# Input products of an LSTM computed for two steps at once in PSUM tiles of their own and copied through a mask, with one gate sum moved to GpSimd

### What does this kernel compute?

```python
def reference(x, cond_1024, L0_cond_Wx, L0_cond_Wh, L0_cond_b):   # x (16, 512, 512), h0 = cond_1024 (16, 512)
    xW = jnp.einsum('ntd,dg->ntg', x, Wx) + b                      # Wx, Wh (512, 2048)
    def step(carry, xw_t):
        prev_h, prev_c = carry
        a = xw_t + prev_h @ Wh
        i = sigmoid(a[:, :H]); f = sigmoid(a[:, H:2*H]); o = sigmoid(a[:, 2*H:3*H]); g = tanh(a[:, 3*H:])
        next_c = f * prev_c + i * g
        next_h = o * tanh(next_c)
        return (next_h, next_c), next_h
    _, hs = scan(step, (h0, zeros), xW over t)
    return x + hs
```

### What does the change do?

- x is laid out by pairs of steps, so that one weight load of x_halves holds 32 columns: 16 sequences of two steps. The input products of a pair go to a PSUM bank x_acc, 512 columns at once (both groups). Three products are kept for each feature tile: high x with high w, low x with high w, high x with low w; low x with low w is left out.
- ScalarE places the bias in x_acc once in two steps, and in each step copies x_acc to acc with a per-row factor (step_mask) that is 1 for the 16 rows of the step and 0 for the other 16.
- Half of the input products of a pair are issued after each step's recurrent products, one pair ahead.
- GpSimd adds the output gate of group 0 in place of the two last column groups of VectorE's L458, and output_gate(0) stands ahead of new_cell(0) on VectorE.
- The work on the x of the next chunk is moved to other steps of the chunk, the products x_sums among it (from step 8 to 6 of a chunk), and ScalarE's two register loads go from the end of step 14 to step 11.

```diff
-        acc = [[psum(f"acc{p}{n}", [128, 512], F32) for n in range(NG)] for p in range(2)]
-        wx_sums = psum("wx_sums", [128, 512], F32)
+        acc = [psum(f"acc{p}", [128, NG, 512], F32) for p in range(2)]
+        x_acc = [psum(f"x_acc{i}", [128, NG, GL], F32) for i in range(2)]
+        wx_sums = acc[1][:, 1, 0:4]
...
+            for t in range(T):
+                pool.wait_ge(turned_ready, NG * t + 1)
+                pool.tensor_tensor(preact[0][:, 6:8], turned[0][:, 6:8, 0, :], turned[0][:, 6:8, 1, :], ALU.add)\
+                    .then_inc(o_preact_ready[0], 1)
...
-            def place_bias(t):
-                for n in range(NG):
-                    act.activation(acc[t % 2][n][:, 0:GL], b_rows[:, n], ACT.Copy, scale=b_scale[t // CHUNK % 2])\
-                        .then_inc(bias_placed, 1)
+            def place_bias(pair):
+                act.activation(x_acc[pair % 2][:], b_rows[:], ACT.Copy, scale=b_scale[2 * pair // CHUNK % 2]).then_inc(bias_placed, 1)
+
+            def fill(t):
+                act.activation(acc[t % 2][:, :, 0:GL], x_acc[t // 2 % 2][:], ACT.Copy, scale=step_mask[:, t % 2:t % 2 + 1])\
+                    .then_inc(acc_filled, 1)
...
+                if t % 2 == 1 and t + 3 < T:
+                    act.wait_ge(acc_filled, t + 1)
+                    place_bias((t + 3) // 2)
                 if t + 1 < T:
-                    place_bias(t + 1)
+                    if t % 2 == 1:
+                        act.wait_ge(x_summed, (t + 1) // 2 + 1)
+                    fill(t + 1)
...
-            def input_part(slot, par, n):
-                for c in range(C):
-                    for w in (w_high["wx"], w_low["wx"]):
+            def input_part(pair, of):
+                for c in of:
+                    for half, w in ((0, w_high["wx"]), (1, w_high["wx"]), (0, w_low["wx"])):
                         for j in range(Q):
-                            pe.matmul(acc[par][n][32 * j:32 * j + 32, 0:GL], x_halves[:, slot, c], w[:, c, n * Q + j],
-                                      start=False, stop=False, skip_group_check=True)
+                            last = pe.matmul(x_acc[pair % 2][32 * j:32 * j + 32], x_halves[:, pair % (CHUNK // 2), c, half],
+                                             w[:, c].rearrange("p (n q) g -> p q n g", q=Q)[:, j],
+                                             start=False, stop=False, skip_group_check=True)
+                return last
...
+            pe.wait_ge(bias_placed, 1)
+            input_part(0, (0, 1, 2, 3)).then_inc(x_summed, 1)
+            pe.wait_ge(bias_placed, 2)
+            input_part(1, (0, 1))
+            pe.wait_ge(acc_filled, 1)
             pe.wait_ge(h_ready, NG)
...
                 if t + 1 < T:
-                    if at + 1 == CHUNK:
-                        pe.wait_ge(x_ready, (t + 1) // QUARTER + 1)
-                    for n in range(NG):
-                        pe.wait_ge(bias_placed, NG * (t + 1) + n + 1)
-                        input_part((t + 1) % CHUNK, 1 - par, n)
-                if at == 8 and chunk + 1 < CHUNKS:
+                    pair = (t + 3) // 2
+                    if 2 * pair >= T:
+                        pe.wait_ge(acc_filled, t + 2)
+                    elif t % 2 == 1:
+                        if at == 13:
+                            pe.wait_ge(x_ready, QUARTERS * (chunk + 1) + 1)
+                        pe.wait_ge(bias_placed, pair + 1)
+                        input_part(pair, (0,))
+                        pe.wait_ge(acc_filled, t + 2)
+                        input_part(pair, (1,))
+                    else:
+                        input_part(pair, (2,))
+                        pe.wait_ge(acc_filled, t + 2)
+                        input_part(pair, (3,)).then_inc(x_summed, 1)
+                if at == 6 and chunk + 1 < CHUNKS:
...
                 turn(0)
-                add_all(0)
+                add_three(0)
                 turn(1)
                 gate_products(0)
                 add_three(1)
+                output_gate(0)
                 new_cell(0)
-                output_gate(0)
                 add_last(1)
```

More of the change, by code:

```diff
@@ L29, in lstm_kernel @@
     GL = 256
-    assert P == 128 and T % CHUNK == 0 and CHUNKS >= 2 and x.shape[1] == T
+    assert P == 128 and T % CHUNK == 0 and CHUNKS >= 2 and x.shape[1] == T // 2
     with ExitStack() as ctx:
@@ L71, in lstm_kernel @@
         inverses = [sb(f"inverses{i}", [128, 4], I32) for i in range(2)]
-        x_ring = [sb(f"x_ring{i}", [128, CHUNK, F], F32) for i in range(2)]
-        x_halves = sb("x_halves", [128, CHUNK, C, 2, B], F16)
+        x_ring = [sb(f"x_ring{i}", [128, CHUNK // 2, 2 * F], F32) for i in range(2)]
+        x_halves = sb("x_halves", [128, CHUNK // 2, C, 2, 2 * B], F16)
+        step_mask = sb("step_mask", [128, 2], F32)
         out_ring = [sb(f"out_ring{i}", [128, HALF, F], F32) for i in range(2)]
@@ L116, in lstm_kernel @@
         bias_placed = sem("bias_placed")
+        x_summed = sem("x_summed")
+        acc_filled = sem("acc_filled")
+        mask_cleared = sem("mask_cleared")
+        mask_ready = sem("mask_ready")
         acc_ready = sem("acc_ready")
@@ L120, in lstm_kernel @@
         gates_ready = sem("gates_ready")
-        o_preact_ready = sem("o_preact_ready")
+        o_preact_ready = [sem(f"o_preact_ready{n}") for n in range(NG)]
         o_ready = sem("o_ready")
@@ L136, in _ @@
                 sp.dma_start(w32["wx"][:, c, 0:Q], wx[:, c, 0:Q]).then_inc(w_loaded["wx"][c], 16)
-            sp.dma_start(x_ring[0][:], x[:, 0:CHUNK, :]).then_inc(x_loaded[0], 16)
+            sp.dma_start(x_ring[0][:], x[:, 0:CHUNK // 2, :]).then_inc(x_loaded[0], 16)
             for c in range(C):
                 sp.dma_start(w32["wh"][:, c, 0:Q], wh[:, c, 0:Q]).then_inc(w_loaded["wh"][c], 16)
-            sp.dma_start(x_ring[1][:], x[:, CHUNK:2 * CHUNK, :]).then_inc(x_loaded[1], 16)
+            sp.dma_start(x_ring[1][:], x[:, CHUNK // 2:CHUNK, :]).then_inc(x_loaded[1], 16)
             for first in range(0, T, QUARTER):
@@ L147, in _ @@
                 if chunk + 2 < CHUNKS:
-                    sp.dma_start(x_ring[chunk % 2][:, at:at + QUARTER], x[:, first + 2 * CHUNK:first + 2 * CHUNK + QUARTER, :])\
+                    ahead = first // 2 + CHUNK
+                    sp.dma_start(x_ring[chunk % 2][:, at // 2:at // 2 + QUARTER // 2], x[:, ahead:ahead + QUARTER // 2, :])\
                         .then_inc(x_loaded[chunk % 2], 16)
@@ L162, in _ @@
                 pool.memset(out_ring[half][:], 0.0).then_inc(out_free[half], 1)
+            for parity in range(2):
+                pool.memset(step_mask[:, parity:parity + 1], parity).then_inc(mask_cleared, 1)
+            pool.wait_ge(mask_cleared, 2)
+            for j in range(Q):
+                for parity in range(2):
+                    pool.memset(step_mask[32 * j:32 * j + B, parity:parity + 1], 1 - parity).then_inc(mask_ready, 1)
+            pool.wait_ge(mask_ready, 2 * Q)
+            for half in range(2):
+                pool.wait_ge(out_free[half], 1)
+            for t in range(T):
+                pool.wait_ge(turned_ready, NG * t + 1)
+                pool.tensor_tensor(preact[0][:, 6:8], turned[0][:, 6:8, 0, :], turned[0][:, 6:8, 1, :], ALU.add)\
+                    .then_inc(o_preact_ready[0], 1)
         @block.scalar
@@ L181, in high_of_x @@
             def high_of_x(chunk, q):
-                steps = slice(QUARTER * q, QUARTER * q + QUARTER)
-                act.activation(x_halves[:, steps, :, 0, :], x_ring[chunk % 2][:, steps, :].rearrange("p t (c b) -> p t c b", b=B),
+                two = slice(QUARTER // 2 * q, QUARTER // 2 * (q + 1))
+                act.activation(x_halves[:, two, :, 0, :], x_ring[chunk % 2][:, two, :].rearrange("p t (c b) -> p t c b", b=2 * B),
                                ACT.Copy, scale=scales[chunk % 2][:, 0:1]).then_inc(x_high_ready, 1)
@@ L198, in _ @@
             act.reg_load(b_scale[0], scales[0][0:1, 3:4].bitcast(I32))
-            def place_bias(t):
-                for n in range(NG):
-                    act.activation(acc[t % 2][n][:, 0:GL], b_rows[:, n], ACT.Copy, scale=b_scale[t // CHUNK % 2])\
-                        .then_inc(bias_placed, 1)
+            def place_bias(pair):
[3 more added lines that the diff above has]
+                    .then_inc(acc_filled, 1)
             act.wait_ge(b_ready, 1)
-            act.wait_ge(acc_opened, 2 * NG)
+            act.wait_ge(acc_opened, 2 * NG + 2)
             place_bias(0)
+            place_bias(1)
+            act.wait_ge(mask_ready, 2 * Q)
+            act.wait_ge(x_summed, 1)
+            fill(0)
             for t in range(T):
@@ L219, in last_gate @@
                 def last_gate(n):
-                    if n == 1:
-                        act.wait_ge(o_preact_ready, t + 1)
+                    act.wait_ge(o_preact_ready[n], t + 1)
                     act.activation(gates[par][n][:, 4, :], preact[n][:, 6:8].rearrange("p c b -> p (c b)"), ACT.Tanh,
```

(77 more changed lines are left out.)

### What did one profiled run look like?

One profiled execution on the slowest core, in us unless ns is written; L12 is line 12 of the kernel. 1 busy time (PEld: TensorE's weight loads), 2 busy tenths in 40 slices (PEclk: granted clock), 3 DMA queues, 4 the chain that ended last, 5 costly groups with the idle time before them and its releaser, 6 DMA issues.

```text
span 1929.7 us, 145599 instructions
## 1 busy us (share of the span) xinstructions
PE 1878.0 (97%) x65588; PEld 1621.7 (84%) x65588; DVE 1819.2 (94%) x9739; ACT 991.1 (51%) x4241; POOL 2.6 (0%) x14
## 2 busy tenths in 40 slices
PE   1999999999999999999999999999999999999998
PEld 1888888888888888888888888888888888888887
DVE  8999999999999999999999999999999999999998
ACT  4455554555554555555555545555555555555554
POOL 0000000000000000000000000000000000000000
PEclk9999999999999999999999999999999999999999
DMA  5000000000000000000000000000000000000000
GB/s 202 15 27 21 22 27 21 21 24 24 21 22 27 21 21 27 22 21 21 27 21 22 27 21 21 23 25 21 22 27 21 21 24 24 22 21 27 18 13 15
DMA packets 39216, 51.56 MB, mean 27 GB/s; under 512 B 4416, under 2 KB 36160, under 8 KB 38592
## 3 DMA queue, kind: packets, MB, share of 16 engines
q1 hardware_dynamic: 37152, 37.77, 6.0%
q10 hardware_dynamic: 1440, 4.49, 0.6%
HBM read 25.46 MB, written 16.78 MB: 22 GB/s over the span
## 4 chain that ended last, share of the span: by engine, by line
PE 90%; DVE 7%; ACT 1%; DMA 1%; issue 0%; ACTq 0%; DVEq 0%
PE acc L261 44%; PE acc L267 23%; PE acc L273 23%; DVE turned L449 1%; DMA wh<-in_wh 1%; ACT x_halves L183 1%; DVE products L466 1%; DVE o_gate L471 0%; DVE preact L458 0%; DVE h_halves L491 0%; ACT acc L202 0%; DVE h_halves L482 0%; DVE wx_low L351 0%; DVE gates L476 0%; DVE wh_low L351 0%
## 5 line engine op out<-in xcount | busy, mean ns | idle before, releaser
L261 PE MATMUL acc<-wx_high,x_halves 128*32 128x256 f16 x16384 | 932.5, 273 | 5.2 <-ACT acc L202 1.8
L261 PE MATMUL acc<-wx_low,x_halves 128*32 128x256 f16 x16384 | 932.6, 273 | 0.6 <-issue 0.3
L273 PE MATMUL acc<-wh_high,h_halves 128*32 128x256 f16 x16384 | 724.7, 275 | 0.0
L267 PE MATMUL acc<-wh_low,h_halves 128*32 128x256 f16 x16384 | 720.9, 274 | 2.4 <-DVE wh_low L351 2.4
L216 ACT ACTIVATE gates<-preact 128x96 f32<-128x96 f32 x1024 | 289.3, 283 | 769.2 <-DVE preact L458 594.0
L449 DVE STREAM_TRANSPOSE turned<-acc 128x256 f32<-128x256 f32 x1024 | 457.0, 446 | 62.3 <-PE acc L273 56.3
L267 PEld LDWEIGHTS acc<-wh_low,h_halves 128*32 128x32 f16 x16384 | 389.8, 96 | 96.5 <-DVE h_halves L482 79.8
L261 PEld LDWEIGHTS acc<-wx_high,x_halves 128*32 128x32 f16 x16384 | 442.9, 97 | 24.8 <-ACT acc L202 11.4
L273 PEld LDWEIGHTS acc<-wh_high,h_halves 128*32 128x32 f16 x16384 | 354.7, 96 | 123.4
L261 PEld LDWEIGHTS acc<-wx_low,x_halves 128*32 128x32 f16 x16384 | 442.9, 97 | 12.3 <-issue 2.3
L202 ACT ACTIVATE acc<-b_rows 128x256 f32<-128x256 f32 x1024 | 345.3, 369 | 0.9 <-issue 0.3
(11 more groups left out here) (62 smaller groups left out, 390.3 us busy)
## 6 DMA issues: line engine op xcount, KB each, us to landing
out<-out_ring SPq DMA_DIRECT2D x128, 128.0 KB, 1.7
x_ring<-in_x SPq DMA_DIRECT2D x120, 128.0 KB, 2.2
wx<-in_wx ACTq DMA_DIRECT2D x4, 512.0 KB, 8.1
wx<-in_wx SPq DMA_DIRECT2D x4, 512.0 KB, 8.1
wh<-in_wh SPq DMA_DIRECT2D x4, 512.0 KB, 16.8
wh<-in_wh ACTq DMA_DIRECT2D x4, 512.0 KB, 17.2
x_ring<-in_x SPq DMA_DIRECT2D x2, 512.0 KB, 16.9
b_rows<-in_b ACTq DMA_DIRECT2D x1, 256.0 KB, 21.5
```

The lines of the kernel that those rows point to most:

```text
L261: pe.matmul(acc[par][n][32 * j:32 * j + 32, 0:GL], x_halves[:, slot, c], w[:, c, n * Q + j], start=False, stop=False, skip_group_check=True)
L267: pe.matmul(acc[par][n][32 * j:32 * j + 32, 0:GL], h_halves[1 - par][:, c, 0:2], w_low["wh"][:, c, n * Q + j], start=False, stop=False, sk ...
L273: last = pe.matmul(acc[par][n][32 * j:32 * j + 32, 0:GL], h_halves[1 - par][:, c, 1:3], w_high["wh"][:, c, n * Q + j], start=False, stop=c ...
```

### How fast was the old version?

| what | value |
|---|---|
| measured time, median of 3 (lowest to highest) | 1928.33 us (1927.99 to 1928.96) |
| profiled execution: its own time / its span | 1931.45 us / 1929.7 us |
| TensorE (PE) busy, granted clock | 1878.0 us (97%), 0.999 |
| VectorE (DVE) busy | 1819.2 us (94%) |
| ScalarE (ACT) busy | 991.1 us (51%) |
| GpSimd (POOL) busy | 2.6 us |
| DVE L458, sum of all gates of group 0 (128 columns), mean | 292 ns |
| DVE L453, sum of three gates of group 1 (96 columns), mean | 253 ns |
| ACT L202, bias of one group (256 columns), mean | 369 ns |
| first input product; four products in the four strips there, start to start | at 42.81 us; 0.21 us |
| last stretch of recurrent products of step 0 starts | at 50.77 us |

### What was expected?

The prediction took the loop through VectorE, 3.65 us a step, as the bound, with TensorE close at 3.5 us or more. Forecast: 1928.3 - 8 (bias waits) - 2.5 (x_sums) + 2 (set-up) = 1920 us, range 1903 to 1938 us.

### What happened to the run time?

About level: a run takes 0.21% less time than it did.

The changed kernel takes 1925.24 us (20 runs, 1925.08 to 1925.56), the kernel before 1929.32 us (20 runs, 1927.99 to 1931.76): a ratio of 0.9979 with a 95% interval of 0.9972 to 0.9985, so 4.1 us less. The forecast was 1920 us. The two profiled spans differ by more, 1929.7 against 1923.5 us, because the profiled execution of the kernel before was itself 2.1 us above the median of its 20 runs.

The account below looks back on a forecast made before the run.

Parts of the forecast that it names:

- a mis-sized recovery: TensorE's backlog: the change recovers what it adds, 8 us of waits for the bias and 2.5 us for the x_sums product.
- the x_sums product: TensorE's queue, once a chunk: its delay to the step goes away, some 2.5 us in all.
- The loop unmoved: Loop through VectorE, first transpose to next: it alone asks for 3.65 us a step, so TensorE's saving mostly becomes idle time.
- the pair: VectorE: smaller sum saves 0.04 us a step, output_gate(0) ahead of new_cell(0) delays the cell about 0.15 us; counted as nothing.
- the waits for the bias: TensorE waiting for ScalarE's bias: 11.4 us in 30 places, of which perhaps 8 us reached the end and is recovered.
- Set-up: Before the recurrence: products of one and a half pairs at half clock stand ahead of it, about 2 us longer.
- ScalarE's wider copies: ScalarE, each step: the wider copies fit its idle time, so no term in the sum.
- A longer loop: Reordered cell or GpSimd beside VectorE adds 0.04 us a step, 20 us, giving 1940 us; slower by over 0.2%: chance 0.22.

### Why was the prediction off: right loop, a mis-sized recovery?

**Main cause of the outcome.** The change took TensorE's input part from 16 fours of 256 columns a step to 6 of 512, and the time fell only from 1929.3 to 1925.2 us, since a step is set by the loop from VectorE's first transpose through ScalarE and back through the recurrent products, 3.65 us with either input part. The chain of the profile gave TensorE 90% of the kernel before, but with all its products in place and only VectorE's first sum made smaller, most steps fell to 3.61 us. After the change TensorE waits 0.38 us a step for VectorE. With two thirds of the remaining input products left out, it waits 1.24 us and the ratio to the kernel before is still 0.9979. The 4 us gained come from two places of each chunk of 16 steps where TensorE's queue had been late: a wait for the bias (3.9 us) and the x_sums product (2.1 us), with 1.4 us lost in a third.

**The loop unmoved: right.** The prediction said that the loop alone asks for 3.65 us, and that GpSimd's share (0.04 us) and the order of the output gate cancel. They do: without GpSimd's sum and without the new order the changed kernel took 1924.5 us, the whole change 1925.2. The change with only the two lines back in their old order took 1906.4 us, a step of 3.61 us. GpSimd's sum and the new order with the old input products took 1930.7 us, no different from before; the same with the old order took 1919.8.

**How the order loses it.** The output gate of group 0 (output_gate(0)) takes 0.15 us of VectorE's queue ahead of the cell of group 0. That cell is what ScalarE's tanh waits for, and the tanh is what the high part of h waits for. The gate has time: in the old order it is computed while ScalarE is still busy with the gates of group 1. The changed kernel started its tanh at 1.77 us of the step, the one with the old order at 1.71, right behind the gates of group 1. The prediction had the 0.15 us right and the end of the tanh nearly so (2.00 us of the step against 1.95 before), and rightly counted nothing for the pair; what it did not price is the same sum without the new order, which was worth 19 us.

**The failed step: the waits for the bias.** The prediction took 11.4 us of waits in 30 places and let 8 us of them reach the end. They were worth 3.9 us: step 14 of each chunk fell from 3.773 to 3.648 us, 0.125 x 31. The 0.4 us of each stall is counted at TensorE's weight load; the first input product started only 0.27 us late, and TensorE's slack of about 0.16 us a step (an estimate: 3.65 us less 32 fours at 0.109 us) swallowed the larger part. With only the bias of that step placed ahead of ScalarE's wait, the kernel before fell from 1930.6 to 1927.7 us. The step time, not the wait in the profile's table of waits, was the row to price it by.

**Smaller terms.** The x_sums product cost 0.069 x 31 = 2.1 us for the 2.5 foreseen. The step that held it gave back 1.0 us more, which are pauses of TensorE in four chunks and not a price of that product. Set-up, put at 2 us more, came out 0.35 us shorter. The recurrent products of step 0 wait for the last weights, which are ready at about 50.7 us in both kernels; the kernel before waited 0.62 and 1.77 us there, and the added products fill those waits down to 0.59 us. Behind the 1.77 us the granted clock was at its lower level (0.50) and the last fours stood 0.21 us apart; in the changed kernel they stood 0.11 us apart, at 1.00. ScalarE's wider copies (641 ns each) did fit its idle time: it was busy 58% of the span and the step stayed. Not foreseen was step 9 of a chunk, where the change puts two dependent operations on the scales into one step: 3.694 for 3.648 us, 1.4 us in all. The sum of the measured terms, 5.9 us, is that of one pair of profiles, and the one of before was 2.1 us above its median; by the medians 4.1 us were gained where the prediction's terms add up to 8.5, taken from a median of 3 runs that was 1.0 us below that of 20.

**A longer loop did not come.** The prediction's strongest way to a slower kernel, 1940 us and so above its own range, was that the reordered cell or GpSimd beside VectorE lengthens the loop by 0.04 us a step. The reorder cost 0.04 us but only against the gain it stood beside. GpSimd hardly slowed VectorE: the sum of three gates that overlaps its 324 ns operation took 257 ns, the one of the other group, with no GpSimd beside it, 252 ns, and that one 253 ns before. The Trainium skill, "SBUF — State Buffer", section "Who interferes with whom", says that a VectorE instruction with two SBUF inputs contends with a GpSimd instruction that reads SBUF, and that the order of issue decides who is blocked. VectorE's sum starts first here (1001.72 against 1001.76 us in one step), and its 257 ns show no such wait; whether GpSimd's 324 ns hold one, no run here shows.

### What carries over to other kernels?

When a 97% busy engine and a dependent loop are nearly equally long, find which one each step waits for before cutting either: here a tenth of one engine's busy time was worth 0.2%, and one line's place in another engine's queue 1%. In an in-order queue, an operation whose result is not yet needed belongs behind the one that another engine waits for. Once the loop is shorter the other cut begins to pay: with the loop at 3.61 us the smaller input part was worth 13.4 us (1919.8 to 1906.4), at 3.65 us 4.6 us (1929.1 to 1924.5).

### What did the runs show that was not expected?

The kernel before scatters over 3.8 us in 20 runs, the changed one over 0.5 us. In its profile seven steps behind the first are 0.2 to 0.4 us longer, 1.9 us in all, each with a pause of TensorE among its input products. In one of them it stood still with nothing to wait for that the profile shows, 0.45 us ahead of a weight load for x_sums where it is 0.21 us in most chunks:

```profile
435.21 0.10 PEld L324 LDWEIGHTS x_sums<-x_top,ones 128*128 128x128 bf16 x1 [0.45 <-issue]
```

In the changed kernel the only steps over 0.1 us above the median of their place are steps 1 and 2 at the very start, where VectorE has two operations on x in one step. What causes the pauses no run here shows. That TensorE's idle time swallows such pauses is an inference: the kernel with GpSimd's sum alone, whose TensorE has little slack, scattered over 6.5 us in 4 runs, and the same change with paired input products over 0.2 us.

A product of four strips with 512 columns started every 0.216 us, one with 256 columns every 0.109 us, so the wide form saves starts but no array time; TensorE saved 0.45 us a step because a feature tile now takes three matmuls of 512 columns for two steps where it took four of that width. The Trainium skill, "TensorE: Matmul & The Clock Gate", section "Wait — 56ns, not 53.3ns?", puts matmuls back to back at their columns over 2.4 GHz and about 2.5 ns more, measured as 215.7 ns for 512; the trace agrees with its 0.216 us.
